# First input tiles and first shared weights ahead of the rest, and a transposition behind the products of its step

## The diff under test

SyncE asks for tiles 0 to 4 as before, and then waits until Ws1 has landed before it asks for tile 5 and the rest. GpSimd asks for Ws2 once tile 7 has landed, and no longer once tile 3 has. On TensorE the turn of a step's tile comes behind that step's up-projection (and router product), no longer ahead of it.

```diff
@@ tensor_first
     for k in range(16 + VAL):
         on = lambda lag: 0 <= k - lag < 16
-        if on(T1):
-            i = k - T1
-            ps = K.bank(6 + i % 2).bitcast(BF16)
-            stage = K.stag[F.stage[("x", i)][0]]
-            w.wait_ge(S.apply, F.appl[("x", i)])
-            w.wait_ge(S.d_id, 16)
-            w.wait_ge(S.xn1, i - 1)
-            for dc in range(NDC):
-                m = te.transpose(ps[:, 128 * dc:128 * dc + 128], stage[:, 128 * dc:128 * dc + 128], K.id[:, :])
-            m.then_inc(S.turned, 1)
         if on(UP):
             j = k - UP
             b, fc = j // 4, j % 4
...
                 m.then_inc(S.logit, 1)
+        if on(T1):
+            i = k - T1
+            ps = K.bank(6 + i % 2).bitcast(BF16)
+            stage = K.stag[F.stage[("x", i)][0]]
+            w.wait_ge(S.apply, F.appl[("x", i)])
+            w.wait_ge(S.d_id, 16)
+            w.wait_ge(S.xn1, i - 1)
+            for dc in range(NDC):
+                m = te.transpose(ps[:, 128 * dc:128 * dc + 128], stage[:, 128 * dc:128 * dc + 128], K.id[:, :])
+            m.then_inc(S.turned, 1)
         if on(VAL):
             v_half(k - VAL, 0)
@@ sync_first
     for i in range(4, 16):
+        if i == 5:
+            w.wait_ge(S.d_ws1, 16)
         sp.dma_start(K.xs[i], K.x0_d[128 * i:128 * i + 128, :]).then_inc(S.d_x[i], 16)
@@ pool_first
     po.dma_start(K.ws1, K.Ws1_d.rearrange("(c p) f -> p c f", p=128)).then_inc(S.d_ws1, 16)
-    w.wait_ge(S.d_x[3], 16)
+    w.wait_ge(S.d_x[7], 16)
     po.dma_start(K.ws2, K.Ws2_d.rearrange("(c p) f -> p c f", p=128)).then_inc(S.d_ws2, 16)
```

## What the kernel has to compute

```python
def _L0_ffn_ref(x, Ws1, Ws2, W1, W2, Wr):
    out_shared = _sq_relu(xf @ Ws1) @ Ws2           # 1024 -> 512 -> 1024
    logits = xf @ Wr
    top_vals, top_idx = jax.lax.top_k(logits, TOP_K)
    rw = jax.nn.softmax(top_vals.astype(jnp.float32), axis=-1).astype(x.dtype)
    ...
    prob = jnp.trunc(prob)
    ...
    return (out_shared + out_routed).reshape(shape)

x = x + 0.5 * _L0_ffn_ref(_layernorm(x, axis=-1), ...)
x = x + _L0_attn_ref(_layernorm(x, axis=-1), ...)   # 16 heads of 64, softmax with a distance term, FFN of 4096
x = x + 0.5 * _L0_ffn_ref(_layernorm(x, axis=-1), ...)
```

## Baseline

| what | value |
| --- | --- |
| time, median of 3 runs | 1341.41 us (1340.9 to 1344.2) |
| profiled execution, its own time | 1341.54 us |
| its span on the slowest core | 1340.0 us |
| TensorE matmul busy | 1223.5 us (91% of the span) |
| VectorE busy | 828.2 us (62%) |
| ScalarE busy | 766.7 us (57%) |
| chain that ended last: TensorE, DMA, VectorE, ScalarE | 72%, 7%, 7%, 5% |
| DMA Ws1, Ws2 (1024 KB in bf16 each), median from issue to landing | 26.2 us |

### One profiled run, no edit

One profiled execution on the slowest core, in us unless ns is written; L12 is line 12 of the kernel. 1 busy time (PEld: TensorE's weight loads), 2 busy tenths in 40 slices (PEclk: granted clock), 3 DMA queues, 4 the chain that ended last, 5 costly groups with the idle time before them and its releaser, 6 DMA issues.

```text
span 1340.0 us, 21123 instructions; the slowest of 8 cores (1330.3 to 1340.0 us)
## 1 busy us (share of the span) xinstructions
PE 1223.5 (91%) x6490; PEld 518.1 (39%) x6612; DVE 828.2 (62%) x1375; ACT 766.7 (57%) x1073; POOL 36.0 (3%) x66
## 2 busy tenths in 40 slices
PE   3899799999978999999899999998899999779995
PEld 1444333333323533333245333333443333356443
DVE  5865146655638755559986545699765548762056
ACT  4765367777746776665667656557575566212222
POOL 1010110000000000000000000000000000000000
PEclk9999999999989999999999999999999999999998
DMA  9967779999995321315962133188622223997524
GB/s 230 245 194 162 133 94 138 135 118 142 127 162 153 96 79 71 130 68 165 283 225 98 68 117 109 70 228 237 207 99 94 99 81 108 292 247 236 185 100 155
DMA packets 119299, 200.27 MB, mean 149 GB/s; under 512 B 55934, under 2 KB 93828, under 8 KB 108296
## 3 DMA queue, kind: packets, MB, share of 16 engines
q1 hardware_dynamic: 90760, 169.35, 41.0%
q0 software_dynamic: 28416, 29.41, 19.0%
HBM read 185.15 MB, written 51.38 MB: 177 GB/s over the span
## 4 chain that ended last, share of the span: by engine, by line
PE 72%; DMA 7%; issue 7%; DVE 7%; ACT 5%; SPq 1%; DVEq 0%; ACTq 0%; POOL 0%; POOLq 0%
PE PS L1080 15%; PE PS L1160 15%; PE PS L1144 14%; PE PS L1066 8%; PE PS L1101 7%; PE PS L927 4%; ACT EB L1706 3%; DMA VV<-Ws 2%; DVE EB L1423 2%; PE PS L1124 2%; PE PS L972 2%; PE PS L951 1%; DMA bo<-XT 1%; PE PS L1177 1%; PE PS L1201 1%
## 5 line engine op out<-in xcount | busy, mean ns | idle before, releaser
L1706 ACT ACTIVATE EB<-PS 128x1024 bf16<-128x1024 f32 x512 | 499.1, 1020 | 277.0 <-PE PS L1066 263.0
L1423 DVE TENSOR_TENSOR EB<-EB,DP 128x1024 bf16<-128x1024 bf16 x512 | 347.9, 687 | 239.0 <-ACT EB L1706 237.7
L1080 PE MATMUL PS<-EB,VV 128*128 128x512 bf16 x974 | 290.8, 382 | 19.5 <-DVE EB L1423 10.9
L1144 PE MATMUL PS<-HT,RG 128*128 128x256 bf16 (+1 forms) x1394 | 250.6, 324 | 10.6 <-DMA RG<-wcW 6.5
L1160 PE MATMUL PS<-RG,H 128*128 128x512 bf16 x1006 | 244.4, 380 | 1.0 <-issue 0.2
L1144 PEld LDWEIGHTS PS<-HT,RG 128*128 128x128 bf16 x1408 | 136.2, 99 | 115.9 <-issue 25.3
L1066 PE MATMUL PS<-QP,KT 64*128 64x512 bf16 x1024 | 155.7, 382 | 14.4 <-ACT EB L1706 12.6
L1160 PEld LDWEIGHTS PS<-RG,H 128*128 128x128 bf16 x1024 | 97.8, 97 | 129.3 <-issue 15.5
L1080 PEld LDWEIGHTS PS<-EB,VV 128*128 128x128 bf16 x1024 | 73.0, 97 | 173.0 <-issue 152.9
L1745 ACT ACTIVATE H<-PS,sm 128x256 bf16<-128x256 f32 (+1 forms) x92 | 52.5, 572 | 89.9 <-PE PS L1144 84.7
L1498 DVE TENSOR_TENSOR Y<-PS,Y 128x512 f32<-128x512 f32 x64 | 44.1, 689 | 77.1 <-PE PS L1160 74.3
(11 more groups left out here) (149 smaller groups left out, 974.8 us busy)
## 6 DMA issues: line engine op xcount, KB each, us to landing
RG<-wcW SPq DMA_DIRECT2D x64, 1024.0 KB, 5.7
wcW<-W1a POOLq DMA_DIRECT2D x8, 1024.0 KB, 22.6
RG<-wcWo SPq DMA_DIRECT2D x8, 1024.0 KB, 8.3
wcW<-W2a POOLq DMA_DIRECT2D x8, 1024.0 KB, 19.0
Y<-x1sp SPq DMA_DIRECT2D x16, 512.0 KB, 7.9
RG<-wcS SPq DMA_DIRECT2D x8, 1024.0 KB, 8.5
XT<-x1sp SPq DMA_DIRECT2D x12, 512.0 KB, 5.5
zsp<-Y SPq DMA_DIRECT2D x12, 512.0 KB, 3.7
```

Source lines behind the costliest of these rows:

```text
L1080: m = te.matmul(K.bank(4 + hh), K.v_weights(uc, 2 * p + hh), K.eb(n)[:, 512 * hh:512 * hh + 512], start=uc == 0, stop=uc == 15, skip_group ...
L1144: m = te.matmul(K.bank(P.bank_of[key])[:, 0:nn], as8(K.slot(kk))[:, dc, 128 * fc:128 * fc + 128], K.HT[:, 512 * dc + lo:512 * dc + lo + nn ...
L1423: ve.tensor_tensor(eb3, eb3, dp, ALU.mult).then_inc(S.pm, 1)
L1706: sc.activation(K.eb(n), K.PS[:, 1024 * sl:1024 * sl + 1024], AF.Exp, bias=-12.0, scale=1.0).then_inc(S.exp, 1)
```

## A guess before measuring

Transfers were taken to bound the first 46 us; up-projections gain some 6 us, but the lead is spent waiting for Ws2, so the down-projection starts about where it did, give or take 3 us: 1341.5 us, range 1335.5 to 1347.

## Timing with the edit

New time over old: 1.0042, so close to no change.

The changed kernel is slower: 1348.58 us (median of 8 runs, disturbed ones among them; the ratios here leave those out) against 1342.05 us, ratio 1.0042, 95% interval 1.0028 to 1.0056, or about 5.6 us. The profiled execution took 1348.51 us; its span on the slowest core, core 5, is 1347.0 us. The mean span of the eight cores went from 1335.6 to 1342.8 us in the two profiles.

The account below looks back on a forecast made before the run.

Parts of the forecast that it names:

- What binds the first 46 us: First 46 us: transfers bound the kernel; the end moves by what the start of the down-projection, at 45.05 us, moves.
- Ws1 at 20 to 23 us: Start of the kernel: with five tiles there by some 16 us, Ws1, then alone, lands by 20 to 23, not 28.
- The up-projections some 6 us earlier: TensorE's first up-projection, which waits 4.49 us for Ws1 and starts at 28.21 us: up-projections start some 6 us earlier.
- Tile 7 at about 31 us: Tile 7, needed by the second block: there at about 31 us, 4 us later than 26.6; lead shrinks to about 5.
- Ws2 in 12 us and 2 or 3 us more, so at 45 us: Before the down-projection: Ws2, asked for at 31 us, lands at 45 us; down-projection starts as now, give or take 3.
- the strongest way to the slower side: Ws2 shares with the tiles as badly as Ws1 did, lands near 51 us; kernel takes 1347 us; slower given 0.26.
- The turn behind the products saves under 1 us, off the path: TensorE's turn of a tile behind the products: saves under 1 us, off the path to the down-projection.
- Slack of the later transfers: Later tiles, the table and Wv: they shift by some 4 us, where slack is seen.

## Review

### Why the prediction was wrong

The forecast was no change, 1341.5 us and at most 1347 us; the kernel took 1348.58 us, 0.42% longer. Two causes of about the same size make up the loss, one for each half of the change, and each was shown by itself.

The first half is the asks. With tiles 5 to 15 held until Ws1 had landed, and Ws2 until tile 7 had, the first down-projection started at 48.8 us instead of 45.4 us on the mean of the eight cores, waiting for Ws2. With these two waits alone, and TensorE's order untouched, it stood 2.5 to 3.9 us for Ws2 on every core, started at 49.0 us, and the time was 1.0034 of before (1.0006 to 1.0062).

The second half is the turn behind the products. It left out three semaphore waits of TensorE that had become redundant, and so moved the code behind the branch at the end of the first stage. TensorE stood 9.35 us there instead of 5.71 us. With the turn moved alone it stood 9.53 us and the time was 1.0039 of before (1.0024 to 1.0054); with three waits put into a path that is never taken the stand of the whole change fell to 4.94 us. Within the stand the instruction queue q8 carried two transfers on every core where the code lay so, and one on every core of the other kernels. The time went from 1.0042 to 1.0027 of before; these two intervals overlap.

Point by point:

- *What binds the first 46 us.* That the end moves by what the start of the down-projection moves was right: 3.4 us there were still 3.5 us at the end of the Wv products, on the mean of the cores.
- *Ws1 at 20 to 23 us.* Right: SyncE, which waits for it, asks for tile 5 at 20.0 to 23.2 us.
- *The up-projections some 6 us earlier.* Wrong: 28.6 us before and after. The prediction looked at when the tiles land and when TensorE can turn them, and not at VectorE's order: the copy of turned tile 3 stands behind the statistics of tile 5, which now lands late. But it cost nothing in the end: in the kernel with the three waits, that copy put ahead let the first up-projection start at 22.0 us, but the down-projection started at 49.3 us, and the time was 1.0028 of before where it had been 1.0027.
- *Tile 7 at about 31 us.* Nearly right: Ws2 is asked for, behind it, at 29.7 us on the mean.
- *Ws2 in 12 us and 2 or 3 us more, so at 45 us.* This is the step of the sum that failed on the asks. The 12 us were read from the old kernel as the distance between the landings of Ws1 and Ws2, that is, from a transfer already under way when its turn came. Asked for afresh against eight tiles of x and the table it took 18.4 to 19.3 us on the eight cores, 18.9 us on the mean: 4.7 us until its first packet where the sum had 2 or 3, and 14.2 us from there where it had 12. It landed at 48.6 us on the mean, and at 51.3 us on the slowest core, which is what the prediction had named as the strongest way to the slower side, 51 us.
- *The turn behind the products saves under 1 us, off the path.* Wrong in size and sign. It cost 3.6 us at a branch more than 100 us later, which the prediction did not look at: it put the new order at a gain of under 1 us and gave no other term for it. And alone it also moved the down-projection by 1.8 us, because the turn of tile 4 stood behind an up-projection that waits for Ws1 and VectorE had the statistics of tile 7 behind that turn. In the whole change those 1.8 us do not show beside the wait for Ws2.
- *Slack of the later transfers.* Right for the change: behind the down-projection the stage keeps its length (36.1 us to TensorE's last wait for VectorE on the slowest core, 35.7 us before).

With the three waits in place, taking back the late ask of Ws2 alone did not help: Ws2 then shared the way with tile 5, and the down-projection started at 51.6 us. With the late ask taken back and VectorE's order mended it started at 47.1 us and the time was 1.0011 of before (0.9995 to 1.0027). The plan to put Ws1 ahead of the tiles gains 6.6 us at the first product and has lost them by the down-projection, since that needs eight tiles and both weights. How much of the 1.7 us that are left there is the turn's, no run tells. What is idle in between was seen: on the slowest core the transfer engines were busy 14% of the stretch from 20 to 24 us, at 24 GB/s, where a core of the old kernel moved 260 GB/s.

What stays open: the halves do not add up in time (1.0039 and 1.0034 alone, 1.0042 together). The turn's 1.8 us, which do not show beside the wait for Ws2, can be part of that; the rest is within the intervals.

### What to carry to other kernels

An ask that waits for another transfer's landing leaves the way nearly empty from the tail of that transfer to its own first bytes; before staging transfers so, add up all that the first product that matters needs, not only what the first product needs. When an engine's queue is reordered, follow each in-order neighbour: a late tile also holds what stands behind its use. And after any edit that changes the number of instructions ahead of a branch, even by a few dropped waits, compare the idle time behind the branch; the three waits in a path that is not taken moved the code back here.

### What the runs showed of the hardware

The place of the code behind a taken branch costs microseconds: TensorE's first two instructions there lay 0.11 us apart in the kernels with 138 waits ahead of the branch or three added ones, and 3.7 to 3.8 us apart on the mean in the two kernels that had three instructions fewer. In these two the instruction queue q8 carried two transfers while TensorE stood, on all eight cores, and in the six others one, on all eight. Over the whole run q8 has 60 transfers on every core of the six, and 60 to 62 on the cores of the two. 0.98 MB in 60 transfers is 16.3 KB each.

The Trainium skill, "Runtime: NRT & Kernel Launch", section "Instruction fetch mechanics", states that code is fetched in blocks of 16 KiB and that a taken branch whose target is not at hand waits for a fetch. By that, the trace agrees: TensorE stands 4.9 to 5.7 us behind this branch, on the mean of the cores, in every kernel whose code lies well, and 3.6 to 3.8 us longer than before in the two kernels where a second transfer follows. The Trainium skill, in the same section, calls the crossing of a block's edge mostly hidden; right behind a taken branch it was not. That the edge lies exactly between the two waits is inferred from the second transfer, which runs between them on all sixteen cores of the two kernels; no run moved it further.

One core of every pair (0 and 1, 2 and 3, and so on) lost more at the start in the profile of the change: its down-projection came at 49.8 to 51.5 us on cores 0, 3, 5 and 7, and at 46.3 to 47.4 us on the others, where before all eight lay within 45.1 to 46.4 us. Why one of two is preferred no run tells.
